# Four-layer graph network on one core: scores in one VectorE operation, counts stored while they are made, a table made in a norm stage, and a padded one-hot block with another order of loads in the last convolution

## What was changed

- `count_matrices`: SyncE stores the counts in five groups of 250 columns for each of the three types, a group when the fifth tile after the last one has been copied out. `finish_counts` stores only `inv` and waits for the counts at its end.
- `emb_tables` is no longer a stage. The same loads, matmuls, copies and operations form the class `EmbTables`, and t7 calls them between its own tiles; the loads stand ahead of the first added arrays on SyncE, the stores at its tile 8.
- `attention`: the score is the larger of two sums, made by one VectorE operation, in all four; it is issued a tile ahead of the product that uses it. ScalarE then takes one exponential. GpSimd's add, ScalarE's relu, its second exponential and VectorE's maximum are gone.
- `convolve`: `ewp` and the one-hot block have 128 rows, of which 122 are zero (two memsets at p7's start), and the matmuls with them read all 128. SyncE loads the node type first, then two pieces of weights, table, biases, the first counts and scale, the other weights, the second counts. In a step the scale of the next chunk comes before the counts of the one after next, and the rows of the third layer's input before the weights.

```diff
+                for g in range(5):
+                    cols = slice(g * N // 5, (g + 1) * N // 5)
+                    sp.wait_ge(acc_free, 2 + TILES // 5 * (g + 1))
+                    for r in range(REL):
+                        sp.dma_start(k.c_dram[r][:, :, cols], k.counts[:, :, r, cols]).then_inc(k.c_out, 16)
...
-                for r in range(REL):
-                    sp.dma_start(k.c_dram[r], k.counts[:, :, r]).then_inc(stored, 16)
...
-                sp.wait_ge(stored, 16 * REL)
+                sp.wait_ge(k.c_out, 16 * REL * 5)
...
+                if tables:
+                    tables.load(sp)
...
+                    if tables and t == 8:
+                        tables.store(sp)
...
+                    if tables and 3 <= t < 7:
+                        tables.combine(dve, (2 * t - 6, 2 * t - 5))
...
+                    if tables and 2 <= t < 6:
+                        tables.round_up(act, (2 * t - 4, 2 * t - 3))
...
+                    if tables and 1 <= t < 5:
+                        tables.multiply(pe, (2 * t - 2, 2 * t - 1))
...
-                    for m in range(NT * len(passes)):
-                        h = passes[m // NT][0]
-                        pool.wait_ge(relus, m + 1)
-                        pool.tensor_tensor(e1[:, m % NE], e1[:, m % NE], d_row[:, h % 2, 1], ALU.add).then_inc(larger, 1)
...
-                    if ones_col:
-                        dve.tensor_scalar(shift[:, 0], d_col[:, h], 1.0 - SLOPE, None, ALU.mult)
-                    else:
-                        dve.tensor_tensor(shift[:, 0], d_col[:, h], most[:], ALU.subtract)
...
+                def scores(m):
+
+                    h, b = passes[m // NT][0], m % NT
+                    if b == 0:
+                        dve.wait_ge(row_out, 3 * (3 * h + 3))
+                    if m >= NE:
+                        dve.wait_ge(exps, m - NE + 1)
+                    dve.scalar_tensor_tensor(e1[:, m % NE], d_row[:, h % 2, 0], s_high[:, h, b:b + 1], d_row[:, h % 2, 1],
+                                             ALU.add, ALU.max).then_inc(larger, 1)
...
                 def weights(p, b):
-                    h, m = passes[p][0], NT * p + b
-                    dve.wait_ge(exps, (1 if ones_col else 2) * (m + 1))
-                    if not ones_col:
-                        dve.tensor_tensor(e1[:, m % NE], e1[:, m % NE], e2[:, m % NE], ALU.max).then_inc(larger, 1)
+                    m = NT * p + b
+                    if m + 1 < NT * len(passes) and (b + 1 < NT or not new_head(p + 1)):
+                        scores(m + 1)
+                    dve.wait_ge(exps, m + 1)
...
-                    e = e2 if ones_col else e1
-
-                    dve.scalar_tensor_tensor(wgt[:, m % NW], e[:, m % NE], 1.0, k.ctot[:, b], ALU.min,
+                    dve.scalar_tensor_tensor(wgt[:, m % NW], e2[:, m % NE], 1.0, k.ctot[:, b], ALU.min,
...
-                    act.activation(e1[:, m % NE], d_row[:, h % 2, 0], ACT.Relu, bias=s_high[:, h, b:b + 1]).then_inc(relus, 1)
...
-                    act.activation(e1[:, m % NE], d_row[:, h % 2, 0], ACT.Exp, bias=s_col[:, h, b:b + 1]).then_inc(exps, 1)
-                    act.activation(e2[:, m % NE], d_row[:, h % 2, 1], ACT.Exp, bias=s_low[:, h, b:b + 1]).then_inc(exps, 1)
...
+                    exponential(m)
...
-        ewp = sb("ewp", [6, 2, cw], F32R) if ew_dram is not None else None
+        ewp = sb("ewp", [128, 2, cw], F32R) if ew_dram is not None else None
...
-                load_w(0, 0, piece_kb[0][1])
...
                     sp.dma_start(type_i, node_type.partition_broadcast(6)).then_inc(type_in, 16)
+                load_w(0, 0, raw_slots)
+                if ew_dram is not None:
+                    sp.wait_ge(ew_cleared, 1)
                     load_emb(0)
...
                 load_counts(a_steps[0])
                 load_scale(a_steps[0])
+                load_w(0, raw_slots, piece_kb[0][1])
                 load_counts(a_steps[1])
-                load_scale(a_steps[1])
...
-                    elif s.chunk + 2 < len(a_steps):
-                        load_counts(a_steps[s.chunk + 2])
-                        load_scale(a_steps[s.chunk + 2])
+                    else:
+                        if s.chunk + 1 < len(a_steps):
+                            load_scale(a_steps[s.chunk + 1])
+                        if s.chunk + 2 < len(a_steps):
+                            load_counts(a_steps[s.chunk + 2])
                     some = load_range(s)
+                    if layer.natural and s.kind == "A" and s.r == len(layer.rels) - 1:
+                        rows_io(s)
                     if some:
                         load_w(*some)
-                    if layer.natural and s.kind == "A" and s.r == len(layer.rels) - 1:
...
+                    dve.memset(ewp[:].bitcast(F32), 0.0).then_inc(ew_cleared, 1)
+                    dve.memset(hi[:, layers[0].kb].bitcast(F32), 0.0).then_inc(ew_cleared, 1)
+                    dve.wait_ge(ew_cleared, 2)
...
-                                ins = pe.matmul(prod, hi[0:6, kb, cols], ewp[:, s.job % 2, :w], start=False, stop=True)
+                                ins = pe.matmul(prod, hi[:, kb, cols], ewp[:, s.job % 2, :w], start=False, stop=True)
...
-                                pe.matmul(prod, ewp[:, s.job % 2, off:off + size], hi[0:6, kb, lo_c:lo_c + n],
+                                pe.matmul(prod, ewp[:, s.job % 2, off:off + size], hi[:, kb, lo_c:lo_c + n],
...
+class EmbTables:
+
+    BANK0 = 4
...
+    def load(self, sp):
+        for n in range(2):
+            sp.dma_start(self.twice[:, n * REL:(n + 1) * REL], self.emb.rearrange("t d -> d t"),
+                         allow_slow_non_contiguous=True).then_inc(self.emb_in, 16)
+        for n, w in enumerate(self.weights):
+            sp.dma_start(self.raw[:, n], w[D:D + 128]).then_inc(self.raw_in[n], 16)
+
+    def store(self, sp):
+        for n in range(REL + 1):
+            sp.wait_ge(self.both_made, 2 * (n + 1))
+            sp.dma_start(self.ew_dram[n], self.both[:, n].bitcast(F32)).then_inc(self.stored, 16)
...
+    def multiply(self, pe, some):
+        pe.wait_ge(self.emb_in, 32)
+        for n in some:
+            pe.wait_ge(self.raw_in[n // 2], 16)
+            if n >= 4:
+                pe.wait_ge(self.both_made, n - 3)
+            at = n % 2 * self.half
+            pe.matmul(self.bank(n), self.twice[:], self.raw[:, n // 2, at:at + self.half],
+                      start=True, stop=True).then_inc(self.product, 1)
+
+    def round_up(self, act, some):
+        for n in some:
+            at = n % 2 * self.half
+            act.wait_ge(self.product, n + 1)
+            act.copy(self.high[:, n // 2, at:at + self.half], self.bank(n)).then_inc(self.high_made, 1)
+
+    def combine(self, dve, some):
+        for n in some:
+            cols = slice(n % 2 * self.half, (n % 2 + 1) * self.half)
+            dve.wait_ge(self.high_made, n + 1)
+            dve.scalar_tensor_tensor(self.both[:, n // 2, cols], self.high[:, n // 2, cols].bitcast(F32),
+                                     self.k.low_row[0:2 * REL], self.bank(n), ALU.mult,
+                                     ALU.add).then_inc(self.both_made, 1)
...
-        emb_tables(nc, k, w["L3_node_emb"], w["L3_w_root1"], w["L3_w_rel1"], ew_dram)
...
-                      extra=(res_dram[:, :D], x_dram), x_out=x_dram, relu2=True, low=h3_lo)
+                      extra=(res_dram[:, :D], x_dram), x_out=x_dram, relu2=True, low=h3_lo,
+                      table=(w["L3_node_emb"], w["L3_w_root1"], w["L3_w_rel1"], ew_dram))
```

148 lines of the change are left out of this document (51 added, 97 removed).

## The computation

```
L0: norm, GAT (4 heads of 192), GAT (2 heads of 96), [x, out] @ Wu + bu
L1: two GCN convolutions
L2: GAT (4 heads of 256), norm, relu, + h0 @ Wr1;  GAT (1 head of 768), norm, + h1 @ Wr2
L3: h = concat(x, node_emb[node_type])            # 768 + 128 features
    three times: h = relu(sum_r mean_r(h @ w_rel[r]) + h @ w_root + b)

GAT: e = leaky_relu(s_src[src] + s_dst[dst], 0.2)
     w = exp(e - max over the edges into dst)
     out = sum(w * h[src]) / sum(w) + bias
```

## The kernel as it stood

| | us |
|---|---|
| median of 3 runs | 4430.41 (4420.84 to 4438.61) |
| profiled execution | 4423.99 |
| its span | 4421.4 |
| TensorE matmul busy | 3446.3 (78%) |
| VectorE busy | 2065.5 (47%) |
| ScalarE busy | 1271.2 (29%) |
| GpSimd busy | 817.4 (18%) |
| mean granted TensorE clock | 0.874 |

### Profiler output for the unedited kernel

The page is one execution under the profiler, slowest core; times in us unless marked ns, Lnnn a source line. Parts: engine busy times, 40 slices in busy tenths (PEclk is TensorE's granted clock), DMA queues, the critical chain, the costliest instruction groups (busy, mean ns, idle before and its releaser), DMA issues. The chain is left out here.

```text
span 4421.4 us, 55899 instructions
## 1 busy us (share of the span) xinstructions
PE 3446.3 (78%) x21784; PEld 3209.4 (73%) x21785; DVE 2065.5 (47%) x3522; ACT 1271.2 (29%) x2035; POOL 817.4 (18%) x750
## 2 busy tenths in 40 slices
PE   8714667758699586775686917999998999999798
PEld 7713566648599585654585807998888999999798
DVE  6736588375432466997666781221112221231111
ACT  2202245252243233432233411222222121232222
POOL 0000155051011040443232101111111111111010
PEclk9955889678799798888798958999999999999999
DMA  0031000002212220000210022222222122122222
GB/s 2 14 106 50 7 1 1 8 1 87 69 36 63 94 73 9 1 0 34 79 47 4 1 107 75 65 56 78 74 68 75 52 67 57 53 71 59 75 62 77
DMA packets 226284, 216.23 MB, mean 49 GB/s; under 512 B 55145, under 2 KB 210831, under 8 KB 225998
## 3 DMA queue, kind: packets, MB, share of 16 engines
q1 hardware_dynamic: 225998, 212.42, 16.3%
HBM read 178.58 MB, written 33.80 MB: 48 GB/s over the span
## 5 line engine op out<-in xcount | busy, mean ns | idle before, releaser
L1452 PE MATMUL psum<-v,g_wgt 125*125 125x256 f32 (+2 forms) x2600 | 564.1, 381 | 180.5 <-DVE g_wgt L1320 167.8
L1452 PEld LDWEIGHTS psum<-v,g_wgt 125*125 125x125 f32 x2600 | 490.2, 211 | 252.1 <-DVE g_wgt L1320 192.3
L2023 PE MATMUL psum<-p_w_hi,h_lo 128*125 128x384 f32 (+1 forms) x1680 | 543.9, 324 | 55.1 <-POOL p_w_lo L1814 18.5
L2084 PE MATMUL psum<-p_c_st,p_v_lo 125*128 125x312 f32 (+1 forms) x1800 | 521.6, 315 | 68.5 <-ACT p_c_st L1860 68.5
L2024 PE MATMUL psum<-p_w_lo,h_hi 128*125 128x384 f32 (+1 forms) x1680 | 533.2, 317 | 0.0
L2026 PE MATMUL psum<-p_w_hi,h_hi 128*125 128x384 f32 (+1 forms) x1680 | 532.1, 317 | 0.0
L2084 PE MATMUL psum<-p_c_st,p_v_hi 125*128 125x312 f32 (+1 forms) x1800 | 515.7, 312 | 0.0
L1812 POOL CAST p_w_hi<-p_w_raw 128x384 fp32r<-128x384 f32 (+1 forms) x212 | 100.5, 474 | 1886.3 <-DMA p_w_raw<-in_L_gnn_w_rel_dram 1128.7
L1860 ACT CAST p_c_st<-p_c 125x624 fp32r<-125x624 uint16 (+2 forms) x450 | 287.5, 679 | 438.1 <-DMA p_c<-c_dram 196.8
L2084 PEld LDWEIGHTS psum<-p_c_st,p_v_lo 125*128 125x128 f32 x1800 | 345.7, 195 | 72.4 <-ACT p_c_st L1860 71.1
L1933 DVE TENSOR_TENSOR p_v_lo<-psum,p_v_hi 125x384 fp32r<-125x384 f32 (+1 forms) x210 | 109.1, 520 | 586.2 <-ACT p_v_hi L1872 586.2
(11 more groups left out here) (219 smaller groups left out, 6195.3 us busy)
## 6 DMA issues: line engine op xcount, KB each, us to landing
p_c<-c_dram SPq DMA_DIRECT2D x45, 761.7 KB
p_w_raw<-in_L_gnn_w_rel_dram SPq DMA_DIRECT2D x96, 192.0 KB
p_c<-c_dram SPq DMA_DIRECT2D x30, 610.4 KB
p_c<-c_dram SPq DMA_DIRECT2D x15, 766.6 KB
p_w_raw<-in_L_gnn_W_dram SPq DMA_DIRECT2D x84, 128.0 KB
c_dram<-counts SPq DMA_DIRECT2D x3, 3051.8 KB
res_dram<-p_fin SPq DMA_DIRECT2D x70, 125.0 KB
p_scale<-inv_dram SPq DMA_DIRECT2D x54, 156.0 KB, 4.6
```

The lines of the kernel that those rows point to most:

```text
L1452: ins = pe.matmul(acc(t), w[:, t * P:(t + 1) * P], v[:, b, h, c:c + wide], start=(b == 0 and first), stop=(b == NT - 1), skip_group_check= ...
L2023: pe.matmul(prod, lo[:, b, cols], w_hi[:, slot, :w], start=(b == 0), stop=False)
L2084: return pe.matmul(ps[:, 2 + u % UB, :n], v[:, b, off:off + size], counts_at[:, :n], start=start, stop=stop, skip_group_check=True)
```

## Forecast, written ahead of the run

Each stage had its own bound: engine chain in g0, VectorE in t7, TensorE in p7, SyncE's queue at the start. 38 − 12 + 80 + 45 + 62 = 213 us off 4424 gave 4211 us, range 4155 to 4290.

## On the chip

The edit saved 4.8% of the run time.

The changed kernel takes 4216.8 us (median of four runs, 4215.4 to 4222.3) against 4431.7 before, a ratio of 0.952 with a 95% interval of 0.951 to 0.954. The forecast was 4211 us in a range of 4155 to 4290. The profiled execution has a span of 4220.1 us, 201.3 less than before.

A forecast was written before the change was run, and what follows sets the result against it.

The forecast's parts named there:

- Counts stored while made: Start: counts stored while counting, table stage gone from here, first row of x at 283 instead of 320.70; 38 us gained.
- stores that pile up: Rival at the start: a 500-B store costs about 22 us, the start gives 16 us, kernel 4233 us; chance 0.16.
- the slower one: Rival: all stages wait in finish_counts until the fifteen stores have landed; at 32 us each, kernel 4472 us; chance 0.02.
- Table in t7: t7: eight added VectorE operations cost 5.3 us and loads ahead of the first add 6 us; 12 us lost.
- Attention: g0 to g3: one VectorE operation makes the score, a head that prepares the next takes 54 us; 80 us gained.
- Padding: p7's products and root units: 128 rows instead of 6 save 0.38 us at each of 118 places; 45 us gained.
- Order of loads in p7: p7: reordered count, scale and weight loads on SyncE cut TensorE's waits and slow-clock time; 62 us gained.
- The count part: p7: waits for count tiles vanish in 384-wide groups and shrink in 256-wide ones; 40 us gained, between 20 and 65.
- the weight part: p7: weights no longer wait behind a scale load; 18 us gained of waits of 10.8 + 10.4.
- The sign given beforehand: p7: if right, under 40 us left in waits for count tiles; still near 68 us would mean transfers bind.
- the clock term: p7: after such a wait TensorE runs 3.7 us at clock 0.50, costing 1.85 us; five waits gone, 9 us gained.
- p3: Stage p3 takes the same load order without counts: no change, 0 us; if wrong, a few us.

The follow-up runs named there:

- the four edits: Changed kernel with weights ahead of rows in natural layers, p7's first weights ahead of counts, inv's store behind t0's loads, t7's table loads later: 4190.2 us.
- the needless add: Changed kernel with one unused GpSimd add per tile put back in g0 and g1 (60 of them): 4300.8 us, ratio 0.972.
- the undo: Changed kernel with the one-hot block's matmuls over 6 rows again, the clearing kept: 4253.6 us, ratio 0.963.
- undoing the loop's part alone: Changed kernel with counts and scale of the chunk after next loaded together again in each step, weights last: 4301.1 us, ratio 0.973.

## Looking back

### Why the prediction was right, and where not

*Counts stored while made (+38, measured 36.6).* The chain was as forecast: a held queue, a late finish_counts, inv's pieces ahead of x. The price was mis-sized on the safe side: three stores of 500-B pieces, 1.875 MB at about 83 GB/s, take 22.6 us, not the 34 of the load nearest in size. The last issues were held 12.94 us, where 15 of delay had been taken; but counting with stores beside it also ended 4.5 us later, for which the sum had nothing, and what in it got slower was not looked for. The two make 18 us of delay, and VectorE's work ended at 267.7, forecast 266: that this came so near is in part luck. With 22.6 of 37 us no backlog could form, which takes away the rival of stores that pile up (first in the prediction's list, called the second in its text) and the slower one.

*Table in t7 (−12, measured −9.8).* Right in both parts: the first add comes 6.7 us later after the stage's start (2471.86 − 2453.13 against 2561.28 − 2549.28), and eight operations are added. Putting the loads two tiles later (the four edits) moved 5.1 us of waiting there and gave 1.6 us, less than t7 varies in the other runs that have the table in it as here (124.0 to 127.7 us).

*Attention (+80, measured 73.9).* Heads of 55.8 us for a forecast 54. Each stage came 1 to 3 us short; from start to start the score takes 1.43 us, where the product's 1.37 had been taken for it, some 4 us over 60 tiles. That the GpSimd add was the cause was argued from two durations; the needless add shows that such an add costs as much.

*Padding (+45, measured 45 from start to start of the matmuls, 39 in TensorE's busy time, 24 to 46 by the undo).* Right. The mechanism was argued from a pair of rows, and 118 such places give it; a quarter of the 39 is lost again in waits for count tiles.

*Order of loads in p7 (+62; undoing the loop's part alone costs 84).* The waits moved as forecast: 47.0 us less in all (131.2 to 84.2), where 53 had been summed. The count part was smaller (28.8 instead of 40: the 384-wide groups lost theirs but for 3 us, the 256-wide ones kept nearly all; the weight part 19.6 for 18, p7's start −2 for −5). The sign given beforehand, under 40 us left in waits for count tiles, holds at L2090 (35.9), not with the third layer's 11.6. Mis-sized was the clock term: 9 us for five waits. In p7 TensorE's matmuls are busy 66.3 us less than before (1612.09 to 1545.83); with 39.0 for the padding, some 27 are left for the clock, and the undo of the loop's part gives 24 for 52 us of waits. Only five waits had been given such a cost, after the earlier trace rows. The others have it too: seven times before, TensorE waited for rounded weights several times in a row, 0.5 to 1.8 us each, and ran at a granted clock of 0.50, its level of 1.2 GHz, for 3.4 to 6.8 us then. One of them, behind waits of 1.46 and 0.55 us (window, PE, clock, DMA share, GB/s, before the change):

```profile
3226.00:3229.00 3.00, 3.00 (x16) 0.50 0.36 106
```

The largest single wait left in p7, 15.6 us in the third layer (16.2 before), the prediction did not name and no run here changes: VectorE waits 8.3 to 9.7 us at a time for rows of x, whose loads stand behind count loads on SyncE, and TensorE for VectorE.

*p3 (0, measured −15.1).* This step failed: "p3 takes the same order without counts: nothing, since the waits named above are not there". The large waits were not there before because the weights stood ahead of the rows. The change put rows, whose stores wait for VectorE, in front of the weights, and so the weights in front of the later rows; VectorE waited for these, TensorE for VectorE (10.3 us instead of 2.5), and its clock fell. The allowance of "a few us" was too small. The same question that the prediction asked of counts and scales, what stands behind a waiting load on its queue, had not been asked of the rows.

Of the sum's 213 us the start, t7 and padding came within 6 us; attention gave 6 less, p3 15 less, p7 8 more (waits 6 less, TensorE's busy time 12 more, the ends 2 more). So the total of 201 for 213 is near because misses of both signs cancel in part.

### What to carry to other kernels

On the one DMA queue of this kernel the order decided more than the bandwidth: for every load that has to wait, list what stands behind it and when that is needed, and put first what frees the next (here the weight pieces that another engine must round). Read TensorE's clock behind each wait as well: here a wait cost nearly half its length again. A GpSimd add beside VectorE's operations was not free here even when nothing in the chain waited for it: take such a step off, or keep the two apart.

### What the runs showed that was not expected

- A GpSimd add of 125 x 1024 that nothing in the chain waits for costs 73 us over 60 tiles in g0 and g1, 1.2 us each; VectorE's bf16 maximum beside it goes from 1.46 to 3.15 us.
- Stores of 500-B and 512-B pieces move at the same 83 GB/s or so.
- TensorE's 9766 matmuls of p7 are busy 24 us longer when it waits 52 us more between them.
